# Four graph layers on one core: layer 2's source one-hots built in layer 0's pass, kept in DRAM and read back

**Trace summary.** The page is one execution under the profiler, slowest core; times in us unless marked ns, Lnnn a source line. Parts: engine busy times, 40 slices in busy tenths (PEclk is TensorE's granted clock), DMA queues, the critical chain, the costliest instruction groups (busy, mean ns, idle before and its releaser), DMA issues. The chain is left out here.

```text
span 7819.4 us, 152128 instructions
## 1 busy us (share of the span) xinstructions
PE 5187.9 (66%) x36805; PEld 3614.7 (46%) x37197; DVE 4374.6 (56%) x21163; ACT 3260.2 (42%) x10711; POOL 5086.3 (65%) x5511
## 2 busy tenths in 40 slices
PE   2444444444589999999996666667666666666664
PEld 2333333333466665666564555554444444444442
DVE  4222222222255555555556999995666766666667
ACT  0000000000035554555553555552466767666664
POOL 4777777777347777777775555551576766666662
PEclk7555555555567777777776999996677777777776
DMA  2111111111135555555554444443111111111111
GB/s 76 40 40 40 40 37 40 40 40 40 31 97 142 142 142 141 143 142 143 142 143 107 148 151 149 150 151 141 48 49 48 48 47 48 47 47 48 47 47 29
DMA packets 538648, 663.22 MB, mean 85 GB/s; under 512 B 135374, under 2 KB 367888, under 8 KB 538193
## 3 DMA queue, kind: packets, MB, share of 16 engines
q0 software_dynamic: 175648, 308.58, 16.8%
q1 hardware_dynamic: 361686, 353.07, 14.8%
q10 hardware_dynamic: 1213, 0.45, 0.0%
HBM read 523.32 MB, written 138.37 MB: 85 GB/s over the span
## 5 line engine op out<-in xcount | busy, mean ns | idle before, releaser
L712 POOL DMA_INDIRECT rows<-rel_rows,idx_slots x1568 | 1503.5, 959 | 665.5 <-issue 451.4
L712 POOL DMA_INDIRECT rows<-src_rows,idx_slots x1568 | 1518.4, 968 | 596.1 <-issue 473.5
L712 POOL DMA_INDIRECT rows<-node_rows,idx_slots x1568 | 1484.0, 946 | 511.9 <-issue 476.5
L1083 PE MATMUL bank<-onehot,ones 128*128 128x512 f32 x1568 | 1172.2, 841 | 88.7 <-issue 88.7
L1092 ACT ACTIVATE onehot<-ident,fresh_slots 128x128 f32<-128x128 f32 x3136 | 994.0, 387 | 539.1 <-PE bank L1083 524.7
L910 DVE TENSOR_TENSOR accT<-bank,accT 96x128 f32 x392 | 112.5, 287 | 1508.1 <-PE bank L888 1508.1
L874 ACT ACTIVATE rows<-edge_in 128x128 f32<-128x128 f32 x392 | 120.4, 309 | 1815.6 <-PE bank L888 1806.3
L1181 PE MATMUL bank<-w_e,edge_in 32*128 32x64 f32 x3136 | 833.6, 354 | 0.0
L888 PE MATMUL bank<-onehot,rows 128*96 128x128 f32 x1568 | 394.9, 433 | 606.5 <-issue 445.3
L888 PE MATMUL bank<-onehot_b,rows 128*96 128x128 f32 x1568 | 393.8, 432 | 584.6 <-issue 584.6
L772 PEld LDWEIGHTS bank<-ident_b,onehot_b 128*128 128x128 bf16 x3136 | 329.1, 128 | 798.3 <-issue 647.9
(11 more groups left out here) (251 smaller groups left out, 11694.9 us busy)
## 6 DMA issues: line engine op xcount, KB each, us to landing
spill<-rows SPq DMA_DIRECT2D x392, 256.0 KB
rows<-spill SPq DMA_DIRECT2D x392, 256.0 KB, 2.7
edge_in<-src_low SPq DMA_DIRECT2D x98, 512.0 KB, 4.2
edge_in<-in_ea_l SPq DMA_DIRECT2D x98, 256.0 KB, 2.8
rows<-node_rows,idx_slots POOLq DMA_INDIRECT x1568
edge_in<-in_eaT_l SPq DMA_DIRECT2D x392, 64.0 KB
rows<-src_rows,idx_slots POOLq DMA_INDIRECT x1568
rows<-rel_rows,idx_slots POOLq DMA_INDIRECT x1568
```

The lines of the kernel that those rows point to most:

```text
L712: pool.indirect_dma_start(out=rows[:, b.slot(ROW_RING), g, 0:width], out_offset=None, in_=table, in_offset=bass.IndirectOffsetOnAxis(ap=id ...
L1083: return pe.matmul(bank, ones[:, :], diag[:, b.slot(2), :, :].rearrange("p g e -> p (g e)"), start=False, stop=True)
```

**Timings so far.**

- median of 3 runs: 7835.03 us (7820.79 to 7837.85)
- the profiled execution, its own time: 7821.22 us
- its span in the trace: 7819.4 us
- layer 0's sweep (85 to 2057 us): 1972 us
- layer 1's sweep (2226 to 4225 us): 1999 us
- layer 2's sweep (4285 to 5325 us): 1040 us
- layer 3's sweep (5544 to 7707 us): 2163 us

**Task.**

```python
h = maximum(layernorm(x), 0)
x = x + L0(h)      # agg[dst] += concat(h[src], edge_attr);  relu(concat(h, agg) @ W.T + b)
h = maximum(layernorm(x), 0)
x = x + L1(h)      # softmax attention over the edges of each destination
h = maximum(layernorm(x), 0)
x = x + L2(h)      # res[dst] += h[src] * (edge_weight * edge_weight_n2)
h = maximum(layernorm(x), 0)
x = x + L3(h)      # rule attention per relation, then a layer norm
```

**Change tried.**

`hot_rows` is a new DRAM tensor that holds, for each batch and partition, 712 bf16 numbers: the 512 of the low one-hot and the 4 x 50 of the high one. Layer 0's sweep builds them: VectorE runs `low` and `high` at lag 2, SP reads the low bits batch by batch (`line`) and stores the finished batch (`keep`, lag 4). Layer 2's sweep reads the batch back (`hots`) into a ring of eight that takes the room of the two one-hot rings, and its `low`, `high` and `lines` are gone. `scales` moves from VectorE to GpSimd, between `weigh` and `mix`. VectorE's order in layer 2 is now pick, add, fold, plain.

```diff
+HOT = BATCH + TILES_PER_BATCH * NODE_TILES
+HOT_RING = 4
...
+        hot_rows = nc.dram_tensor("hot_rows", (N_BATCHES, P, HOT), BF16).ap()
...
+        onehots = sb("onehots", [P, 2, ONEHOT_RING, TILES_PER_BATCH, P], BF16)
+        onehot_b, onehotT = (onehots[:, n, :, :, :] for n in range(2))
+        hot_in = onehots[:, :, :, :, :].rearrange("p t s g n -> p (t s g n)")[
+            :, 0:ROW_RING * HOT].rearrange("p (s e) -> p s e", e=HOT)
+        hot_room = onehotT.rearrange("p s g n -> p (s g n)")
+        hot_out = hot_room[:, 0:HOT_RING * HOT].rearrange("p (s e) -> p s e", e=HOT)
...
 # sum_sweep, SP
+                        def line(b):
+                            free(sp, s_low, b, 2)
+                            sp.dma_start(low_line[:, b.slot(2), :],
+                                         src_low[0:1, bass.ds(b.v * BATCH, BATCH)]
+                                         .to_broadcast([P, BATCH])).then_inc(s_line[b.slot(2)], 16)
+
+                        def keep(b):
+                            done(sp, s_low, b)
+                            done(sp, s_high, b)
+                            sp.dma_start(hot_rows[bass.ds(b.v, 1), :, :].rearrange("o p e -> (o p) e"),
+                                         hot_out[:, b.slot(HOT_RING), :])\
+                              .then_inc(s_kept[b.slot(HOT_RING)], 16)
+                        pipeline(sp, [(0, stream), (0, line),
+                                      (4, index_stage(sp, a["src_l"], s_rows, s_idx)), (4, keep)],
                                  unroll=GATHER_UNROLL)
...
 # sum_sweep, VectorE
+                        def low(b):
+                            landed(dve, s_line, b, 16)
+                            if not b.early(HOT_RING):
+                                dve.wait_ge(s_kept[b.slot(HOT_RING)], b.uses(HOT_RING) * 16)
+                            dve.tensor_scalar(hot_out[:, b.slot(HOT_RING), 0:BATCH],
+                                              low_line[:, b.slot(2), :], lane[:, :], None,
+                                              ALU.is_equal).then_inc(s_low, 1)
...
-                        pipeline(dve, [(0, build), (6, add)])
+                        pipeline(dve, [(0, build), (2, low), (2, high), (6, add)])
...
 # kept_sum_sweep, SP
+                        def hots(b):
+                            free(sp, s_picked, b, ROW_RING)
+                            sp.dma_start(hot_in[:, b.slot(ROW_RING), :],
+                                         hot_rows[bass.ds(b.v, 1), :, :].rearrange(
+                                             "o p e -> (o p) e"))\
+                              .then_inc(s_hot[b.slot(ROW_RING)], 16)
...
-                        pipeline(sp, [(0, lines), (0, reload)])
+                        pipeline(sp, [(0, hots), (0, reload)])
...
 # kept_sum_sweep, GpSimd
+                        def scales(b):
+                            done(pool, s_fact, b)
+                            free(pool, s_message, b, RING)
+                            pool.tensor_tensor(edge_scale[:, b.slot(RING), :],
+                                               fact[:, b.slot(RING), :, 1], tiles_of(weight, b),
+                                               ALU.mult).then_inc(s_scale, 1)
...
-                        pipeline(pool, [(5, weigh), (3, mix)])
+                        pipeline(pool, [(5, weigh), (3, scales), (3, mix)])
...
 # kept_sum_sweep, VectorE
                         def fold(b):
                             done(dve, s_picked, b)
                             free(dve, s_part, b, RING)
+                            free(dve, s_scale, b, RING)
...
-                        pipeline(dve, [(2, pick), (0, low), (2, fold), (0, high), (2, scales),
-                                       (7, add), (4, plain)])
+                        pipeline(dve, [(2, pick), (7, add), (2, fold), (4, plain)])
```

More of the change, by code:

```diff
@@ L831, in sweep @@
                 with Phase(nc, name) as ph:
-                    s_onehot, s_joined, s_sum, s_added = (
-                        ph.sem(n) for n in ("onehot", "joined", "summed", "added"))
+                    s_onehot, s_joined, s_sum, s_added, s_low, s_high = (
+                        ph.sem(n) for n in ("onehot", "joined", "summed", "added", "low", "high"))
+                    s_line = [ph.sem(f"line{n}") for n in range(2)]
+                    s_kept = [ph.sem(f"kept{n}") for n in range(HOT_RING)]
                     s_idx = [ph.sem(f"idx{n}") for n in range(2)]
@@ L919, in sweep @@
                 with Phase(nc, name) as ph:
-                    (s_low, s_high, s_found, s_picked, s_fact, s_scale, s_part, s_mixed, s_relu,
+                    (s_found, s_picked, s_fact, s_scale, s_part, s_mixed, s_relu,
                      s_message, s_onehot, s_sum, s_added) = (
                          ph.sem(n) for n in (
-                             "low", "high", "found", "picked", "fact", "scale", "part", "mixed",
+                             "found", "picked", "fact", "scale", "part", "mixed",
                              "relu", "message", "onehot", "summed", "added"))
                     s_far = [ph.sem(f"far{n}") for n in range(ROW_RING)]
-                    s_line = [ph.sem(f"line{n}") for n in range(2)]
+                    s_hot = [ph.sem(f"hot{n}") for n in range(ROW_RING)]
                     block = ph.open()
@@ L960, in find @@
                         def find(b):
[L961 removed]
+                            landed(pe, s_hot, b, 16)
                             free(pe, s_picked, b, 2)
@@ L1012, in weigh @@
                                 .then_inc(s_message, 1)
-                        pipeline(pool, [(5, weigh), (3, mix)])
+                        pipeline(pool, [(5, weigh), (3, scales), (3, mix)])
                     @block.vector
                     def _(dve):
[L1017 to L1023, removed]
-                        def high(b):
-                            free(dve, s_picked, b, ONEHOT_RING)
-                            wide = [P, TILES_PER_BATCH, NODE_TILES]
-                            dve.tensor_tensor(
-                                onehot_b[:, b.slot(ONEHOT_RING), :, 0:NODE_TILES],
-                                iota_b[:, 0:NODE_TILES].unsqueeze(1).to_broadcast(wide),
-                                tiles_of(src_high, b).unsqueeze(2).to_broadcast(wide),
-                                ALU.is_equal).then_inc(s_high, 1)
                         def pick(b):
                             done(dve, s_found, b)
-                            done(dve, s_high, b)
+                            landed(dve, s_hot, b, 16)
                             if not b.early(1):
```

38 lines of the change are left out of this document (16 added, 22 removed).

**Effect.** Change in run time: -3.6%.

The changed kernel takes 7547.7 us in the median of 8 runs (7533.0 to 7554.9), before 7826.7 us (8 runs, 7818.9 to 7837.9): a ratio of 0.9642, 95% interval 0.9631 to 0.9652, or 279 us less. The forecast was 201 us less. The profiled execution has a span of 7559.8 us, 260 us under the 7819.4 of before; its own time, 7561.6 us, lies some 14 us over the median, and layer 3's gathers, which the change does not touch, take 13 us longer from first to last than in the profile of before (2174.7 against 2161.3).

The account below looks back on a forecast made before the run. VectorE bounds layer 2 and GpSimd layer 0; plain taking turns with GpSimd would then bound layer 2. -217 (layer 2) + 6 (start) + 10 (gathers) = -201 us, from 7835.0 to 7634 us; range 7530 to 7745.

Parts of the forecast that it names:

- What bounds the kernel: Sweeps run one after the other; VectorE sets layer 2's pace (2.653 us a batch), GpSimd layer 0's (5.03 us).
- The next bound in layer 2: Layer 2: plain can't run beside GpSimd's three instructions, so 2.10 us a batch instead of 2.653, a gain of 217 us.
- The loop's turn: Layer 2: VectorE's 0.76 us once in eight batches falls largely into its slack; 0.03 us a batch added.
- The loop's gap: Layer 2 before: VectorE stands 0.76 us once in eight batches, when the loop turns over, with nothing the profile names.
- The read back: Layer 2: reading the stored one-hots hides behind the ring of eight; 1.44 us a batch, under 2.10.
- rival B: Layer 2: the one-hots' read back is late, 2.31 us a batch, 7717 us in all; chance 15%.
- Layer 0, the start: Layer 0: index loads stand behind the reads of low bits, so the first gather comes later, +6 us.
- Layer 0, the gathers: Layer 0: VectorE's low and high may hold up the gathers, taken at +10 us.
- Rival A: Layer 2: VectorE stays the bound at 1.87 us a batch, 7544 us in all; chance 20%.
- Rival C: Layer 2: scales on GpSimd costs 0.66 us like a big instruction, 2.60 us a batch, 7830 us; chance 7%.
- Rival D: Layer 0: the new one-hots stop the gathers, up to 0.70 us a batch, 7898 us in all; chance 6%.
- the likeliest case: Layer 2: the forecast's own case, 2.07 to 2.2 us a batch, 7600 to 7680 us; chance 52%.

Follow-up runs that it names:

- e7: The changed kernel with one more small VectorE instruction in each layer 2 batch, a sum over 8 elements behind fold: 7556.6 us, ratio to before 0.9659.
- e8: The changed kernel with plain's first operand in layer 2 read from PSUM instead of SBUF: 7524.5 us, ratio to before 0.9615.
- e5: The changed kernel with scales of layer 2 back on VectorE, behind plain: 7660.8 us, against 7820.1 us for before.
- e10: The kernel before with only VectorE's add of layer 2 moved from behind scales to behind pick: 7792.7 us, ratio to before 0.9957.
- e11: The changed kernel with plain reading PSUM and layer 0's index loads first, plus layer 0's low as a tensor_tensor with two SBUF tensors: 7582.0 us.
- e12: The changed kernel with plain reading PSUM and layer 0's index loads first, plus layer 0's high reading PSUM and sums on four banks: 7497.8 us.
- e4: The kernel before with only scales of layer 2 moved from VectorE to GpSimd: 7788.8 us, ratio to before 0.9950.

**Why the prediction came out as it did, step by step.**

- **What bounds the kernel** held. Layer 2 was VectorE's, layer 0 was GpSimd's.
- **The next bound in layer 2** held as a mechanism: e7 and e8 show that plain and GpSimd's instructions take turns, and that this and not VectorE sets the 1.861 us. **Its price failed.** The step was the sum 0.60 + 0.68 + 0.66 + 0.13 + 0.03 = 2.10 us. Measured are 0.60 for plain, 0.68 for mix, 0.58 for weigh, of which the last 0.10 lie beside plain, and 0.09 for scales: 1.85 in the loop. The weigh of before was recorded with 0.66 beside low and high; at the end of its sweep, where neither runs, it is 0.61, as in e5 and here. Counting each instruction whole was wrong by the 0.10 in which one ends and the other has begun. The loop's turn, for which I added 0.03, does not show. So 0.08 for weigh, 0.10 for the overlap, 0.04 for scales, 0.03 for the loop: 0.25 us a batch too much (0.24 against the mean of 1.861), some 95 us, and so the forecast has 217 us for layer 2 where 301 were measured (first to last pick, 1028.3 to 727.5); the other 10 or so are the sweep's start and end, which the 2.653 us of before held.
- **The loop's gap** was read from the row as a cost of the loop. It was a register load behind a wait, and the new order took it away: 32 us by e10. The price of 0.20 for scales was too high for the same reason: 0.07 by e10. I did not see that the order by itself did something.
- **The read back** held: the transfers stay hidden, at 235 GB/s, more than the 192 that I took as the bound of the other side. That bound was an unproven limit: rival B fell.
- **Layer 0, the start** held: +6 forecast, 6.8 measured (11.1 against 4.35 us).
- **Layer 0, the gathers:** +10 forecast, 20 measured. The step took the four `build` instructions, which hardly lengthen a gather, as its lower bound and chose a value near it. Build is a `tensor_scalar`, high has two SBUF tensors, and e11 and e12 show that this makes most of the difference.
- **Rival A** gave 7544 us and the kernel takes 7547.7, but not by its mechanism: VectorE has slack in front of plain (e7), and it becomes the bound only when plain no longer meets GpSimd (e8). That its 1.87 and the measured 1.861 agree is chance. **Rival C** fell with the 198 ns of scales in e8, although the changed kernel's own profile, with a mean of 626 ns, would have seemed to bear it out. **Rival D** was there, but small: 0.05 us a batch (20.5 / 392), not 0.70.
- **The signs in the profile** came in part: plain lengthened (0.78 us), find not waiting for `hot_rows`, the first gather at 93.6 us, the median gather at 945 ns. Layer 2's sweep of 738 us lies under the 800 to 860 named, and the wait showed neither in mix nor in weigh (725 and 626 ns in the mean) but in scales, 626 ns where 0.1 to 0.3 us was named.
- The range of the likeliest case alone, 7600 to 7680, missed; the whole range, 7530 to 7745, holds the time, because of a rival that was right for another reason.

**What to carry to other kernels.**

Before work goes from VectorE to GpSimd, add up, beside each engine's own sum, a third line with VectorE's instructions that read two SBUF tensors and all of GpSimd's: the largest of the three is where to look first. In the changed kernel the batch was 0.10 us under that third line (1.85 against 0.60 + 0.68 + 0.58 + 0.09 = 1.95). It can also be well over the largest, 2.136 us in e5 where that is about 1.86, and e4 and e10 show that a `tensor_scalar` with one SBUF tensor can belong into the line too. If that line is the bound, try first whether one operand can lie in PSUM, which here cost nothing and gave 23 us. And read a long small instruction as a wait until a run has shown that it is work: look at what ends just before it does.

**What the runs showed of the hardware that was not expected.**

- A GpSimd instruction that only issues a gather is held up by VectorE instructions with two SBUF tensors: 0.94 to 1.36 us in the case above. The Trainium skill, "SBUF — State Buffer", section "Who interferes with whom", infers that descriptor generation and a `tensor_tensor` don't contend; the 73 us of e11 and the 13 us of e12 differ from that, and the measurement decides.
- A bf16 `tensor_scalar` on VectorE is held up by a GpSimd `tensor_tensor`: from start to start it takes 0.48 us (e4) and 0.42 us (e10) instead of 0.27.
- The same comparison of 128 x 512 float32 takes 0.67 us with its first operand in PSUM and in SBUF alike (e8 and the earlier trace rows).
- A multiplication of 128 x 4 numbers on GpSimd is recorded with 0.20 us when nothing stands in its way, and takes 0.09 to 0.15 us of the queue.
